# Recommender kernel: pair tiles stored ready for use, and the feature towers run between the products

### What does this kernel compute?

```python
dense_out = jnp.maximum(dense_features @ dw1 + db1, 0.0) @ dw2 + db2
idx = jnp.argmax(sparse_features[:, :, None] == tokenizers[None, None, :], axis=2)
gathered = emb_tables[jnp.arange(emb_tables.shape[0])[None, :], idx]
h = jnp.maximum(jnp.einsum('bfe,feh->bfh', gathered, sw1) + sb1, 0.0)
sparse_out = jnp.einsum('bfh,fho->bfo', h, sw2) + sb2
concat = jnp.concatenate([dense_out, sparse_out.reshape(sparse_out.shape[0], -1)], axis=1)
outer = jnp.einsum('bi,bj->bij', concat, concat)
logits = jnp.maximum(outer.reshape(concat.shape[0], -1) @ pw1 + pb1, 0.0) @ pw2 + pb2
return jax.nn.sigmoid(logits).squeeze()
```

### What was edited?

The steps keep their number, 128 of two tiles and a half one, and the 48 matmuls of a whole step. The tiling is of blocks of 32 features by 32. The weights of a step come packed in the order of use, one transfer of 1 MB; the turned features (`turned`, a ring of three) and the repeated ones (`upper`) are read from DRAM into SBUF in the layout of use, and the shuffles and the copies of `staged` are gone. Step 0 and 1 use the dense tower alone, whose first layer takes packed inputs; three matmuls of zeros stand ahead of it. Table 0's tower runs between the products of steps 0 and 1, which leave out bank 7 until it is free; the others run two at a time inside steps 4, 6 and 8, in bank 7, whose sum is parked meanwhile. Below, the core of the diff, the added lines only; `UNROLLED` is 10, and `TOWER_BANK` is 7.

```diff
+N_BLOCKS, S = 8, 32
+C = N_BLOCKS * S
+def plan_steps():
+    steps = [(0, 1, 0, (0, 4)), (0, 1, 0, (8, 12))]
+    for b in range(1, N_BLOCKS):
+        for r in range(0, S, 8):
+            partners = b + 1 if r < S // 2 else b
+            for turn in (r, r + 4):
+                for a in range(0, partners - 1, 2):
+                    steps.append((a, 2, b, (turn,)))
+            if partners % 2:
+                steps.append((partners - 1, 1, b, (r, r + 4)))
+    return steps
...
+                slot = step % W_RING
+                if step >= W_RING:
+                    sp.wait_ge(w_tail_ready, w_before(step - W_RING + 1))
+                tiles = 2 if step < LAST else 1
+                sp.dma_start(w_in[:, slot, 0:tiles], pair_pack[step, :, 0:tiles]).then_inc(w_loaded[slot], 16)
...
+            def load_turned(n):
+                b, r = V_LOADS[n]
+                slot = n % V_RING
+                if n >= V_RING:
+                    sp.wait_ge(prod_ready, x_before(V_STEPS[n - V_RING][-1] + 1))
+                sp.wait_ge(feat_stored[b], 16 if b == 0 else 32)
+                for k in range(2):
+                    sp.dma_start(turned[:, slot, k, :], feat_rows(64 * b + r + 4 * k, [[1, 4], [1, 32]])
+                                 ).then_inc(turned_loaded[slot][k], 16)
...
+            def store_features(f):
+                sp.wait_ge(feat_ready, f + 1)
+                for h in range(NH):
+                    sp.dma_start(feat_rows(64 * (f + 1), [[1, 64]], (h * HALF, HALF)),
+                                 feat[64 * h:64 * h + 64, f % 2, :]).then_inc(feat_stored[f + 1], 16)
...
+            store_features(0)
+            load_turned(1)
+            load_upper(1)
+            load_turned(2)
+            load_weights(6)
+            n = 3
+            for step in range(7, LAST + 1):
+                load_weights(step)
+                done = step - W_RING
+                if done in WINDOWS:
+                    for f in WINDOWS[done]:
+                        store_features(f)
+                    for f in WINDOWS[done]:
+                        load_upper(f + 1)
+                while n < V_LAST and V_STEPS[n - V_RING][-1] <= done:
+                    load_turned(n)
+                    n += 1
...
+            def tower_evictions(f):
+                k = f % 2
+                w = tower0[:] if f == 0 else towers[:, f - 1, :]
+                act.wait_ge(transposed, f + 1)
+                nc.scalar.copy(tower_in_t[:, k, :], psum[:, TOWER_BANK, :]).then_inc(in_t_ready, 1)
+                act.wait_ge(layer1_done, f + 1)
+                nc.scalar.activation(tower_hid[:, k, :], psum[:, TOWER_BANK, :], ACT.Relu,
+                                     bias=w[:, 2 * P:2 * P + 1]).then_inc(hid_ready, 1)
+                act.wait_ge(layer2_done, f + 1)
+                if f >= 2:
+                    act.wait_ge(feat_stored[f - 1], 32)
+                nc.scalar.activation(feat[:, k, :], psum[:, TOWER_BANK, :], ACT.Identity,
+                                     bias=w[:, 2 * P + 1:2 * P + 2]).then_inc(feat_ready, 1)
...
+                dve.wait_ge(x_tail_ready, x_before(step - 1))
+                first, second = upper[:, a:a + n_a, :], turned[:, slot, rounds[0] // 4 % 2:rounds[0] // 4 % 2 + 1, :]
+                if n_a == 2:
+                    second = second.to_broadcast([P, 2, B])
+                else:
+                    first, second = first.to_broadcast([P, 2, B]), turned[:, slot, 0:2, :]
+                v.tensor_tensor(prod[:, parity], second, first, ALU.mult).then_inc(prod_ready, 1)
...
+            for step in range(2, LAST):
+                weight_tail(step)
...
+                    product_tail(step)
+                if step + 1 < LAST:
+                    multiply(step + 1)
...
+                if step + 2 <= LAST:
+                    sum_weights(step + 2)
+                if step in WINDOWS:
+                    k = sorted(WINDOWS).index(step)
+                    dve.wait_ge(bank_closed, k + 1)
+                    if k == 0:
+                        dve.wait_ge(warmed, 3)
+                        ins = v.tensor_copy(parked[:], psum[:, TOWER_BANK, :])
+                    else:
+                        dve.wait_ge(bank_parked, k)
+                        ins = v.tensor_tensor(parked[:], psum[:, TOWER_BANK, :], parked[:], ALU.add)
...
+            def step_products(step, parity):
+                for term in range(3):
+                    wait_term(term, step)
+                    for u in range(2):
+                        for bank in range(8):
+                            ins = product(bank, term, parity, u)
                 ins.then_inc(steps_done, 1)
...
+            def tower_transposes(f):
+                pe.wait_ge(gathered[f], BT * 16)
+                for t in range(HT):
+                    slots = tower_in[:, f, t, :, :].rearrange("p h e -> p (h e)")
+                    ins = pe.transpose(psum[:, TOWER_BANK, t * P:(t + 1) * P], slots, ident[:])
+                ins.then_inc(transposed, 1)
+            def tower_layer1(f):
+                w = tower0[:] if f == 0 else towers[:, f - 1, :]
+                pe.wait_ge(in_t_ready, f + 1)
+                pe.matmul(psum[:, TOWER_BANK, :], w[:, 0:P], tower_in_t[:, f % 2, :], start=True, stop=True
+                          ).then_inc(layer1_done, 1)
...
+            def window_step(step, tables):
+                parity = step % 2
+                others = [(term, u, bank) for term in range(3) for u in range(2) for bank in range(7)]
+                cuts = [0, 6, 14, 20, 26, 32, 38, 42]
+                for n in range(7):
+                    for at in range(cuts[n], cuts[n + 1]):
+                        term, u, bank = others[at]
+                        if (u, bank) == (0, 0):
+                            wait_term(term, step)
+                        product(bank, term, parity, u)
+                    if n < 6:
+                        f = tables[n // 3]
+                        if n % 3 == 0:
+                            if n == 0:
+                                pe.wait_ge(bank_parked, sorted(WINDOWS).index(step) + 1)
+                            else:
+                                pe.wait_ge(feat_ready, f)
+                            tower_transposes(f)
+                        elif n % 3 == 1:
+                            tower_layer1(f)
+                        else:
+                            tower_layer2(f)
+                pe.wait_ge(feat_ready, tables[1] + 1)
+                for term in range(3):
+                    for u in range(2):
+                        ins = product(TOWER_BANK, term, parity, u, start=term == 0 and u == 0)
+                ins.then_inc(steps_done, 1)
+            pe.wait_ge(warm_zeros, 1)
+            for _n in range(3):
+                pe.matmul(psum[:, 0, 0:256], parked[:, 0:P], parked[:, 0:256], start=True, stop=True
+                          ).then_inc(warmed, 1)
+            pe.wait_ge(dense_loaded, 16)
+            pe.matmul(psum[:, TOWER_BANK, :], dense_in[:, HALF:HALF + P], dense_in[:, 0:HALF], start=True, stop=True
+                      ).then_inc(dense_layer1, 1)
...
+                pe.wait_ge(dense_hid_ready[h], 1)
+                seed(0, h, 2 + h).then_inc(seed_upper, 1)
+                seed(1, h, 4 + h).then_inc(seed_turned, 1)
+            pe.wait_ge(w_head_ready, 1)
+            pe.wait_ge(x_head_ready, 1)
+            for bank in (0, 2, 4):
+                product(bank, 0, 0, 0, start=True)
```

More of the change, by code:

```diff
@@ L33, with step_tiles, rec_kernel @@
 P = 128
-def rec_kernel(nc, dense, sparse, tokens, emb, dw1, db1, dw2, db2, sw1, sb1, sw2, sb2, pw1, pb1, pw2, pb2, out):
-    B, D_DENSE = dense.shape
+N_BLOCKS, S = 8, 32
[11 more added lines that the diff above has]
+    return steps
+STEPS = plan_steps()
+LAST = len(STEPS)
+def step_tiles(step):
+    a, n_a, b, rounds = STEPS[step]
+    return [(a + i, b, turn) for turn in rounds for i in range(n_a)]
+def rec_kernel(nc, dense_pack, seed_pack, query_pack, tokens, emb, tower_pack0, tower_pack, head_pack, pair_pack, out):
+    B = out.shape[0]
     F, CARD, E = emb.shape
[L39 to L42, removed]
+    N_HID = pair_pack.shape[-1]
     HALF = 512
[L44 to L66, removed]
+    BT, NH, NT = B // P, B // HALF, N_HID // P
+    HT = HALF // P
+    W_RING, V_RING = 4, 3
+    WINDOWS = {4: (1, 2), 6: (3, 4), 8: (5, 6)}
+    UNROLLED = 10
     CHUNK = 1000
@@ L70, in rec_kernel, with x_before, w_before @@
     Q = BT * F
-    assert CARD % CHUNK == 0 and CARD % TOK_P == 0 and STEPS == 129
+    assert CARD % CHUNK == 0 and CARD % TOK_P == 0 and LAST == 128 and NT * NH == 8
+    X_PIECES = {0: 4, 1: 2, 2: 2}
+    W_PIECES = {0: 2}
+    def x_before(step):
+        return sum(X_PIECES.get(s, 1) for s in range(step))
+    def w_before(step):
+        return sum(W_PIECES.get(s, 1) for s in range(step))
+    V_LOADS = [(0, 8)] + [(b, r) for b in range(1, N_BLOCKS) for r in range(0, S, 8)]
```

(305 more changed lines are left out.)

670 lines of the change are left out of this document (225 added, 445 removed).

### What does the profiler show before the change?

One profiled execution on the slowest core, in us unless ns is written; L12 is line 12 of the kernel. 1 busy time (PEld: TensorE's weight loads), 2 busy tenths in 40 slices (PEclk: granted clock), 3 DMA queues, 4 the chain that ended last, 5 costly groups with the idle time before them and its releaser, 6 DMA issues.

```text
span 1473.6 us, 16091 instructions
## 1 busy us (share of the span) xinstructions
PE 1429.7 (97%) x6246; PEld 1170.6 (79%) x6246; DVE 1221.6 (83%) x1068; ACT 395.3 (27%) x297; POOL 75.2 (5%) x67
## 2 busy tenths in 40 slices
PE   2789999999999999999999999999999999999999
PEld 1567888888888888888888888888888888888887
DVE  1867898888898888888888887988889888889894
ACT  1333223223222232222322222223222232222223
POOL 6860000000000000000000000000000000000000
PEclk9999999999999999999999999999999999999999
DMA  4424332422424333233332233322333323324320
GB/s 141 134 84 129 127 130 85 135 93 87 140 85 130 98 114 103 96 101 99 114 111 89 92 107 114 106 93 87 117 110 101 98 85 116 110 95 135 123 77 1
DMA packets 66337, 154.39 MB, mean 105 GB/s; under 512 B 11793, under 2 KB 11793, under 8 KB 66322
## 3 DMA queue, kind: packets, MB, share of 16 engines
q1 hardware_dynamic: 63070, 151.34, 32.5%
q0 software_dynamic: 1792, 1.84, 0.6%
q10 hardware_dynamic: 1460, 1.05, 0.3%
HBM read 153.14 MB, written 1.05 MB: 105 GB/s over the span
## 4 chain that ended last, share of the span: by engine, by line
PE 93%; POOL 5%; issue 2%; ACT 0%; DMA 0%; DVE 0%; POOLq 0%; DVEq 0%
PE psum L756 92%; POOL tower_in L359 5%; PE psum L738 0%; PE psum L747 0%; DMA tower_in<-in_L_rec_emb_tables,row 0%; POOLq L73 0%; ACT result L476 0%; PE psum L734 0%; PE psum L820 0%; POOL rank_i L341 0%; DVEq L508 0%; DVE tower_in_t L706 0%; ACT hidden L469 0%; ACT hidden L401 0%; POOL w L339 0%
## 5 line engine op out<-in xcount | busy, mean ns | idle before, releaser
L756 PE MATMUL psum<-x_head,w_head 128*128 128x512 f32 x2056 | 491.9, 389 | 2.9 <-ACT feat L407 2.1
L756 PE MATMUL psum<-x_head,w_tail 128*128 128x512 f32 x2056 | 491.7, 389 | 0.0
L756 PE MATMUL psum<-x_tail,w_head 128*128 128x512 f32 x2056 | 491.7, 389 | 0.0
L756 PEld LDWEIGHTS psum<-x_head,w_head 128*128 128x128 f32 x2056 | 385.7, 188 | 84.6 <-ACT feat L407 4.6
L756 PEld LDWEIGHTS psum<-x_head,w_tail 128*128 128x128 f32 x2056 | 385.9, 188 | 80.2
L756 PEld LDWEIGHTS psum<-x_tail,w_head 128*128 128x128 f32 x2056 | 385.9, 188 | 80.2
L431 ACT CAST w_head<-w_ij 128x1024 fp32r<-128x1024 f32 x129 | 135.0, 1047 | 990.5 <-PE psum L756 933.1
L606 DVE STREAM_SHUFFLE prod<-cur 128x1024 f32<-128x1024 f32 x254 | 332.0, 1359 | 0.0
L619 DVE TENSOR_TENSOR w_tail<-w_ij,w_head 128x1024 fp32r<-128x1024 f32 x129 | 157.7, 1222 | 192.5 <-ACT w_head L431 192.5
L624 DVE TENSOR_TENSOR x_tail<-prod,x_head 128x2048 fp32r<-128x2048 f32 x129 | 294.1, 2280 | 8.7 <-ACT x_head L433 8.7
L612 DVE TENSOR_TENSOR prod<-prod,cur 128x2048 f32<-128x2048 f32 x127 | 291.7, 2297 | 0.4
(11 more groups left out here) (49 smaller groups left out, 57.2 us busy)
## 6 DMA issues: line engine op xcount, KB each, us to landing
w_ij<-in_L_rec_pw SPq DMA_DIRECT2D x257, 256.0 KB
w_ji<-in_L_rec_pw SPq DMA_DIRECT2D x127, 512.0 KB
staged<-features_dram SPq DMA_DIRECT2D x16, 512.0 KB
staged<-features_dram SPq DMA_DIRECT2D x64, 128.0 KB
features_dram<-feat ACTq DMA_DIRECT2D x4, 256.0 KB, 3.1
tower_in<-in_L_rec_emb_tables,row POOLq DMA_INDIRECT x56, 3.4
w_ji<-in_L_rec_pw SPq DMA_DIRECT2D x1, 256.0 KB
w<-in_L_rec_sw SPq DMA_DIRECT2D x7, 8.0 KB, 2.4
```

The source lines that it names most:

```text
L756: return pe.matmul(psum[:, bank, :], w[:, parity, u, nt * P:(nt + 1) * P], x[:, parity, u, cols(h)], start=start, stop=stop)
```

### How long did it take before?

| what | value |
|---|---|
| median of 3 runs | 1473.16 us |
| the profiled execution's span | 1473.6 us |
| TensorE matmul busy | 1429.7 us, 97% |
| VectorE busy | 1221.6 us, 83% |
| ScalarE busy | 395.3 us, 27% |
| DMA | 154.39 MB, mean 105 GB/s |

### What was expected?

TensorE was taken to bound the kernel; 1398 us of products plus 12 + 17 + 4 + 6 + 3 + 5 gave 1445 us, taken as 1443 us for overlap, range 1434 to 1453 us in 8 of 10 cases.

### Faster or slower?

The edit hardly moved the run time (+0.44%).

The changed kernel takes 1485.07 us (median of 20 runs, 1480.29 to 1488.37), the kernel before 1477.69 us beside it (1471.39 to 1484.47). The ratio is 1.0044, with a 95% interval of 1.0029 to 1.0059: a little slower, where 1443 us was forecast; within 1% of the kernel before had been given a chance of 0.04. The profile is of one of its shorter executions.

The account below looks back on a forecast made before the run.

Parts of the forecast that it names:

- TensorE bounds the kernel: Whole kernel: TensorE sets the time; all 6168 products keep shapes and weight loads and cost 1398 us in both kernels.
- 0.2267 us a product stays: Product matmuls on TensorE: 0.2267 us each, as in 5976 products in 1354.84 us before the change.
- The first product at 12 us: Start: step 0 needs only the dense tower, so the first product comes at 12 us, against 53.7 us before.
- Towers for 2.4 us each between products: Embedding towers, now between products: about 2.4 us of TensorE each, 17 us for seven.
- the 3 us of waits: The three window steps, with towers between their products: 3 us of waits added to the sum.
- The waits of the first steps: Start: 4 us for thin work in step 0 and 6 us ahead of step 2.
- The 6 us: Ahead of step 2: table 0's features stored (3.1 us), read back, multiplied (2.3 us) and cast, 6 us in all.
- the transfers fit: Transfers: about 1.23 MB a step, 113 GB/s at 10.9 us a step, where slices reach 141.
- The forecast's rival: Transfer limit over all steps: at 105 GB/s, 11.7 us a step, about 1550 us; chance of slower 0.02.
- The rest of the sum, 1445 us: Whole kernel: the other terms of 1398 + 12 + 17 + 4 + 6 + 3 + 5 = 1445 us.

### Why was the prediction wrong?

The forecast was 1443 us, 1434 to 1453 us; the kernel took 1485.1 us, beside 1477.7 us before. The main cause of the outcome: the feature blocks are read back from DRAM with a pattern whose slowest dimension is 4, and they move at the rate of about four of the 16 DMA engines. While only such reads were in the hardware queue it moved 96 GB/s on 24.1% of the engines, and TensorE stood still for most of that time. With the same bytes and order, each block cut into four transfers of 32 rows, the queue filled 94.1% of the engines, and the kernel took 1452.0 us, 0.982 of the kernel before, instead of 1485.1 us, 1.0044 of it. With each block cut into two transfers of slowest dimension 2, it moved 49 GB/s, and the kernel took 1613.4 us. So the change holds a gain of 1.8% (interval 1.4 to 2.2%), and the block reads cost all of it and 0.4% more.

Where the time went, by the profiled executions (1473.6 us before, 1478.6 us after, 1450.6 us with the cut reads):

| part | before | changed | cut reads |
|---|---|---|---|
| start of step 3, after 144 products | 86.5 | 80.0 | 64.0 |
| towers that TensorE does later, and their waits | 16.0 | 14.0 | 14.0 |
| stop in step 12, with slow matmuls behind it | - | 12.1 | - |

The towers inside steps 4, 6 and 8 cost 4.66 us a step (15.54 us instead of the 10.88 us of a plain one). The 12.1 us are the 28.0 us between the two profiles, less the 15.9 us at the start of step 3; read off the trace, the stop is 9.37 us of idle time, 0.35 us one step earlier and 1.9 us of slow matmuls behind it, 11.6 us. What is left, the other products and the end, agrees within 1.5 us in all three.

Point by point:

- TensorE bounds the kernel, and 0.2267 us a product stays: right. Behind the stops the changed kernel ran 5570 products in 1264.58 us, 0.2270 us each.
- The first product at 12 us: right, 11.84 us; in four kernels edited only behind the start it came at 13.90 us.
- Towers for 2.4 us each between products: right, 4.66 us for two, and without the 3 us of waits that were added for them.
- The waits of the first steps, put at 4 us in step 0 and 6 us ahead of step 2, are the step that failed. The 6 us were made of a store (3.1 us), the reading back, a multiply (2.3 us) and a cast, which leaves less than 1 us for the reading back. The store took 2.96 us, as forecast; the block that step 2 waited for longest landed 17.90 us after its issue, third in a row of blocks of 0.5 MB. TensorE's stops for blocks measured 4.75, 5.71 and 6.86 us, and the matmuls behind the last two ran at half speed at first (8 in about 3.6 us, where 16 take that at full speed). By the forecast's terms step 3 would have started at 57 us (12, 144 products for 32.6, a tower for 2.4, 4 and 6 us). It started at 80.0 us, and at 64.0 us with the cut reads.
- That the transfers fit failed with it. The forecast compared a mean need of 113 GB/s with a slice of 141 GB/s; the mean came to 119 GB/s. Past about 210 us that is enough, and TensorE doesn't stop again. In the first 200 us, though, blocks, stores and weights come together, and four engines with a backlog hold up all that has a part on them: a store of features, 3.1 us before, took 13.94 us from 170 us on, while the queue moved 104 GB/s on 25.3% of the engines, and a step's weights took 18.66 us. This is the stop in step 12, about 12 us for which the sum had no term. The forecast's rival had a limit on transfers too, but as a flat mean over the whole span (1550 us), which isn't what happened.
- The rest of the sum, 1445 us, holds roughly: with the reads spread over all engines the kernel takes 1452.0 us, 1 us inside the range. Its step 3 still starts 7 us later than the sum has it, and the 3 us of waits in the window steps didn't come.

The queue's order was the rival cause. Issuing the repeated blocks behind the next step's weights took away the late stop, 1470.8 us, and left the early ones. With the reads spread as well the order gained nothing (1450.6 us). The three matmuls of zeros ahead of the dense tower did not matter: 1485.7 us without them.

### What carries over to other kernels?

Price a transfer by its pattern, not by its bytes: look at the slowest dimension of both sides, and when a queue shows few GB/s at a share near 4/16 while something waits for it, cut the transfer so that every piece has many rows outermost (32 on both sides here), but no finer than that needs, since every piece has to be issued. A mean rate over the span says nothing of a start in which every engine waits for one transfer. When work is moved off a path, ask what now has to arrive before the first steps can run.

### What did the runs show of the hardware?

- Rate follows the slowest dimension: 49 GB/s at 2 (1.9 engines busy), 96 GB/s at 4 (3.9), 228 GB/s at 32 (15). The last step is not in proportion: 25 GB/s an engine at 2 and at 4, 15 GB/s in the cut reads. In the changed kernel, the queue, mostly weights of 128 rows, moved 410 GB/s from 8 to 10 us, with all 16 engines busy. Why an engine moves less in pieces of 32 rows was not tried.
- A transfer over all 16 engines is held up by one over four: the weights of a step, 1 MB, took 4.9 us to land in the median and 18.66 us when issued right behind two such blocks. A store of 128 KB took 13.94 us behind such blocks, and 2.4 us in the median with the cut reads.
- A piece of 128 KB took SyncE 0.42 us to issue, one every 0.46 us in the row of ten of the cut reads; a whole block of 512 KB took it 0.50 us in the changed kernel.
- The row of the granted clock can miss a slow stretch. In the changed kernel it says 0.50 from 12 to 20 us; with the cut reads it says 1.00 there, yet the first three products, at 11.84 and at 13.90 us, took 1.65 us in both. There the duration of a matmul tells more than the row.
